# Pacing the gathers of returned expert rows in the last layer by one pair of tiles or one small clear each

### What does this kernel compute?

```python
logits = xt @ gate_w.T + gate_b
probs = sigmoid(logits)
w, idx = top_k(probs, 2)
w = w / (sum(w, -1) + 1e-08)
ge = sum(one_hot(idx, 6) * w[..., None], axis=1)
for e in range(6):
    h = silu(xt @ ew1[e].T) * (xt @ ew3[e].T)
    y = y + ge[:, e:e + 1] * (h @ ew2[e].T)
z = silu(xt @ fc1.T) * (xt @ fc2.T) @ fc3.T
x = x + s * silu(y + z)          # s: output of the layer's attention
```

### Which lines change?

Each of the 64 gathers gets a wait ahead of it. A counter begins, for each set, at the number of pairs that hold the set plus 3, or where it stands if that is more; while it is under 40, the gather waits until that many pairs are saved, and the counter goes up by one. From there on, each gather follows a memset of a 128x256 f32 tile that nobody reads, and waits for its end. Counted out: the 16 gathers of the first set wait for 14 to 29 saved pairs, the first 10 of the second set for 30 to 39, and the other 14 and all 24 of the third set follow a memset each.

```diff
+        idle = mem.sb("l3x_idle", [P, 2 * P])
...
-                def bring(b):
-                    for k, to in enumerate((st.g, st.xn)):
-                        pool.indirect_dma_start(to[:, b, :], None, r.made[0:r.tiles_of(r.set_of(b)).stop * r.TILE, :],
-                                                bass.IndirectOffsetOnAxis(r.slot[:, k, b:b + 1], 0)).then_inc(returned[b // GB], 16)
-
+                def bring(b, k, to):
+                    pool.indirect_dma_start(to[:, b, :], None, r.made[0:r.tiles_of(r.set_of(b)).stop * r.TILE, :],
+                                            bass.IndirectOffsetOnAxis(r.slot[:, k, b:b + 1], 0)).then_inc(returned[b // GB], 16)
+
+                link = Chain(pool, pool_step)
+                asked = 0
                 for s in r.sets:
                     for n in range(RING):
                         pool.wait_ge(stored[n], 16 * len(range(n, stored_by[s], RING)))
                     pool.wait_ge(sent_sems[s], 32 * r.size[s])
+                    asked = max(asked, stored_by[s] + 3)
                     for b in range(BLK)[r.blocks(s)]:
-                        bring(b)
+                        for k, to in enumerate((st.g, st.xn)):
+                            if asked < PAIRS:
+                                pool.wait_ge(y_saved, asked)
+                                asked += 1
+                            else:
+                                link(pool.memset(idle[:, :], 0.0))
+                            bring(b, k, to)
```

More of the change, by code:

```diff
@@ L4176, in last_experts @@
         names = ["turned", "xt_saved", "w_copied", "h1_ready", "h3_ready", "act_ready", "hidden_ready", "y_ready", "y_saved", "part_ready",
-                 "total_ready", "gate_ready", "gated", "combined", "kept"]
+                 "total_ready", "gate_ready", "gated", "combined", "kept", "pool_step"]
         with phase(nc, ["l3x_" + n for n in names], spent=list(spent) + loaded + stored) as (block, _, sems):
             (turned, xt_saved, w_copied, h1_ready, h3_ready, act_ready, hidden_ready, y_ready, y_saved, part_ready, total_ready, gate_ready,
-             gated, combined, kept) = sems
+             gated, combined, kept, pool_step) = sems
             def tiles_of(dram, i):
```

### What did one profiled run look like?

One profiled execution on the slowest core, in us unless ns is written; L12 is line 12 of the kernel. 1 busy time (PEld: TensorE's weight loads), 2 busy tenths in 40 slices (PEclk: granted clock), 3 DMA queues, 4 the chain that ended last, 5 costly groups with the idle time before them and its releaser, 6 DMA issues. The chain is left out here.

```text
span 2199.8 us, 47278 instructions
## 1 busy us (share of the span) xinstructions
PE 1833.5 (83%) x17809; PEld 1340.6 (61%) x17809; DVE 1371.5 (62%) x3466; ACT 1104.0 (50%) x2885; POOL 906.2 (41%) x988
## 2 busy tenths in 40 slices
PE   6899999878558556988679969689999999998754
PEld 4656666666458555555465536566767777776752
DVE  6768888574225365566268852168888777776426
ACT  7757777412025344222254345266666767765431
POOL 4159500134432353037552262633335656643244
PEclk9689999887678766999865579899999999999877
DMA  4270200021115313412420024530000000000432
GB/s 156 43 32 2 36 6 2 18 65 31 33 48 165 98 47 86 137 19 38 113 75 2 22 64 96 97 130 1 1 1 11 17 17 16 17 8 15 123 98 72
DMA packets 182542, 113.35 MB, mean 52 GB/s; under 512 B 72208, under 2 KB 167344, under 8 KB 181680
## 3 DMA queue, kind: packets, MB, share of 16 engines
q1 hardware_dynamic: 161568, 83.71, 15.1%
q0 software_dynamic: 19456, 25.45, 5.4%
q10 hardware_dynamic: 1296, 1.19, 0.2%
HBM read 56.29 MB, written 54.00 MB: 50 GB/s over the span
## 5 line engine op out<-in xcount | busy, mean ns | idle before, releaser
L3858 ACT ACTIVATE l_prob<-l_ps,l_neg_max 128x128 f32<-128x128 f32 (+1 forms) x512 | 208.2, 419 | 0.4 <-DVE l_neg_max L4009 0.4
L2415 DVE TENSOR_REDUCE l0a_peak<-l0a_ps 128x2 f32<-128x512 f32 x256 | 167.7, 686 | 57.6 <-PE l0a_ps L2282 55.8
L3702 POOL TENSOR_TENSOR l_prob<-l_prob,l_total 128x256 f32<-128x256 f32 x128 | 77.8, 607 | 293.1 <-DVE l_total L4015 293.1
L2372 ACT ACTIVATE l0a_prob<-l0a_pst 128x512 f32<-128x512 f32 x256 | 139.0, 596 | 79.7 <-PE l0a_pst L2287 79.0
L2282 PE MATMUL l0a_ps<-l0a_qk 32*128 32x256 f32 x1024 | 151.7, 412 | 5.9 <-DVE l0a_peak L2415 4.5
L2287 PE MATMUL l0a_pst<-l0a_qk 32*128 32x256 f32 x1024 | 147.0, 403 | 0.2 <-ACT l0a_prob L2372 0.2
L4021 DVE COPY l_prob_t<-l_pt 128x768 f32<-128x768 f32 x128 | 122.5, 957 | 33.2 <-PE l_pt L3788 33.2
L3703 POOL TENSOR_TENSOR l_prob<-l_prob,l_total 128x512 f32<-128x512 f32 x128 | 132.4, 1034 | 0.0
L2282 PEld LDWEIGHTS l0a_ps<-l0a_qk 32*128 32x128 f32 x1024 | 96.4, 191 | 49.8 <-issue 43.2
L4005 DVE TENSOR_TENSOR l_ps<-l_ps,future 128x512 f32<-128x512 f32 x128 | 89.4, 698 | 45.3 <-PE l_ps L3778 45.3
L3788 PE MATMUL l_pt<-ident,l_prob 128*128 128x128 f32 x768 | 104.9, 273 | 0.0
(11 more groups left out here) (617 smaller groups left out, 5072.9 us busy)
## 6 DMA issues: line engine op xcount, KB each, us to landing
l0x_rows<-l0x_sent SPq DMA_DIRECT2D x43, 128.0 KB
l0x_made<-l0x_y SPq DMA_DIRECT2D x43, 128.0 KB
l0x_sent<-zero SPq DMA_DIRECT2D x21, 256.0 KB, 3.4
l3x_sent<-zero SPq DMA_DIRECT2D x20, 256.0 KB, 3.7
l3x_rows<-l3x_sent SPq DMA_DIRECT2D x40, 128.0 KB
l3x_made<-l3x_y SPq DMA_DIRECT2D x40, 128.0 KB
l_band<-zero SPq DMA_DIRECT2D x16, 272.0 KB, 6.6
l0f_weights<-in_L_ffn_W_dram SPq DMA_DIRECT2D x4, 1024.0 KB, 12.4
```

Of the source, the lines that this page charges most:

```text
L2372: act.activation(prob[:, (n // 2) % 2, 2 * (n % 2) + j, :, :].rearrange("p t s -> p (t s)"), pst[(2 * n + j) % 3][:, :, :].rearrange("p t ...
L2415: dve.tensor_reduce(to, ps[(2 * m + j) % 3][:, :, :], AX.X, ALU.max, negate=True).then_inc(max_ready, 1)
L3858: act.activation(prob[:, m % 4, h, cols], ps[m % 2][:, h, cols], ACT.Exp, bias=neg_max[:, m % 4, h, t:t + 1], accum_out=total[:, m % 4, h, ...
```

### How long did it take before?

| | |
|---|---|
| timed runs, median (lowest to highest) | 2026.46 us (2022.25 to 2026.62) |
| profiled execution, span | 2199.8 us |
| PE, DVE, ACT, POOL busy | 83%, 62%, 50%, 41% |
| mean granted TensorE clock | 0.860 |
| indirect (software dynamic) DMA queue | 19456 packets, 25.45 MB, 5.4% of 16 engines |
| gathers in the stage, first and last start | 2055.7 and 2178.1 us |

### Did it help?

Change in run time: +0.73%.

The change makes the kernel slower: 2042.45 us, median of 4 runs (2038.86 to 2045.93), against 2024.36 us for the kernel before in the same comparison (4 runs, 2019.28 to 2026.62). The medians differ by 18.1 us. The ratio of the runs is 1.0073, with a 95% interval from 1.0047 to 1.0099: a loss of 14.8 us, between 9.5 and 20.0.

The account below looks back on a forecast made before the run. TensorE bounds quiet stretches, about 1.55 us a pair; beside back-to-back gathers everything stands still. 2026.5 plus 28 us for the longer gather tail, less a little for real stalls, gives 2052 us, range 2001 to 2061.

Parts of the forecast that it names:

- The step that the standstills belonged to the trace: Beside GpSimd's gathers: most stalls, 26 us in the second set, some 15 first, 12 at the end, come from tracing.
- The step that the last group's sums wait for the last gather, so that the gathers are the path to the end: Behind the last pair: the last group's sums wait for the last gather, costing 28 us on the end-setting path.
- The rival that pacing removes real standstills, at 2001 us: Beside gathers: stalls real in timed runs, pacing removes them; 53 us saved, 28 spent; faster by over 0.2% 0.33.
- The step that sized the tail before: Behind the last saved pair, kernel before: 24 gathers, the last issued 33 us behind that pair.
- The step that priced a gather with its clear at 1.65 us: Behind the last pair: a memset of some 0.31 us and two handshakes take a gather from 1.28 to about 1.65 us.

### Why the direction of the prediction was right and its size was not

**The main cause.** GpSimd's row of gathers behind the last pair of tiles sets the end of the kernel, before and after, and the change makes it longer. The kernel after takes 2042.45 us, the one before 2024.36. From the last saved pair to the last issued gather it is 41.3 us in a second, undisturbed trace of the kernel before and 59.9 us after, 18.6 us more; the end follows 10.8 us after the start of the last gather in both. The timed medians differ by 18.1 us; by the ratio of 1.0073 it is 14.8 us (9.5 to 20.0).

**The two parts of the cause.** Behind the last pair there are 37 gathers instead of 31, as the gathers that wait for one more pair start 1.56 us apart, a pair's time, instead of 1.25; and each of the 37 follows a clear, so that they start 1.60 us apart on average ((2030.23 - 1972.50) / 36) instead of 1.32 ((2008.60 - 1968.91) / 30). Six more gathers at 1.32 us make 7.9 us, and 37 times 0.28 us make 10.4. Kernels with one part each bear this out. The waits for a pair without the clears took 2032.85 us: they cost 7.3 us of that distance in the trace, and 6.9 us in time by the ratio to before. The clears without the waits took 2037.91 us: 11.9 and 12.1 us. Together that is 19.2 us in the traces, against 18.6 for both parts at once, and 19.0 by the ratios, against 14.8 (9.5 to 20.0).

**The step that the standstills belonged to the trace: right.** The forecast took most of the idle time beside the gathers, some 53 us, for a product of the tracing, because the traced execution was 173 us longer than the timed ones. The kernel before, traced again, took 2021.15 us with a span of 2019.4, TensorE was busy for 23.00 of 23.00 us beside 18 gathers, and the waits without a cause (41.1 us on one line of an earlier stage in the first trace) were gone everywhere. The forecast still took a little, about 2.5 us, off the loss for stalls that are real; there were none, and that this brought its 2052 us nearer to the measured time is luck. They belonged to that one execution rather than to tracing as such: no other trace and no timed run showed them. What disturbed it is not known.

**The step that the last group's sums wait for the last gather, so that the gathers are the path to the end: right, but the trace at hand did not show it.** In the first, disturbed trace of before, VectorE was so late that the last sums began 12.4 us after the last gather had been issued (by 2179.05):

```profile
2191.47 1.12 DVE L4356 SCALAR_TENSOR_TENSOR l3x_part_sum<-ffn_out,l3r_weight,l3x_py 128x128 f32<-128x128 f32 x4
```

There the end came 21.7 us after the last gather's start, and the gathers had time to spare. In the undisturbed trace it came 10.8 us after, and there was none.

**The rival that pacing removes real standstills, at 2001 us: wrong.** There was nothing to remove. The saves of the 40 pairs span 61.1 us with the gathers back to back and 61.0 us with one gather a pair.

**The step that sized the tail before: missed, and it carries most of the error.** The forecast distrusted the disturbed trace for its standstills but took from it that the last gather is issued 33 us behind the last saved pair. While the other engines stood still, GpSimd went on and caught up: the last of the second set's gathers was issued 20.8 us before the last pair was saved (at 2146.07).

```profile
2124.32 0.94 POOL L4394 DMA_INDIRECT xn_tok<-l3x_made,l3r_slot  x1 [0.30 <-issue]
```

Undisturbed, the second set's gathers begin at 1947.42 us, 20.8 us ahead of the end of the last save at 1968.21. At 1.25 us each the 24 of them need 30 us, so 7 are still to come when the last pair is saved, and it is 31 gathers and 41.3 us behind the last pair, where the forecast had 24 and 33. That is 8.3 of the 9.4 us by which the forecast loss of 28 us exceeds the traced 18.6. The other 1.1 us are in the row after: 59.9 us, where 61 were forecast.

**The step that priced a gather with its clear at 1.65 us: nearly right.** The clear took 0.33 us where 0.31 was interpolated, but the handshakes cost next to nothing: the clear begins as the gather's issue ends, and 0.27 us follow it where 0.30 us lay idle before. So the regular step is 1.55 us, 0.30 more than without. Some gathers took longer to issue, up to 1.66 us, which brought the mean to 1.60 and the tail to 59.9 us, against 61 in the forecast.

**The transfers set no pace.** From its start to its landing the last gather took 2.46 us before, 2.42 after, 2.57 with the waits alone and 2.44 with the clears alone. The Trainium skill, "DMA: Bandwidth & Descriptors", section "Anatomy of one DMA — SWDGE (gpsimd) path", puts the fixed part of such a DMA at about 2.0 us, most of it the confirmation that the data has landed; the trace agrees in size, with 2.42 to 2.57 us in all for 128 rows, but no run here shows how the time divides. As most gathers start 1.25 or 1.55 us apart, these transfers overlap, and only the last one's is on the path.

### What carries over to other kernels?

Before an idle stretch of a trace is repaired, set the trace's span beside the timed runs; where the span is much longer, trace the same kernel again, and take from the disturbed trace neither the stalls nor the distances between engines, since an engine that went on while others stood still looks earlier than it is. Where a queue of small DMAs on one engine outlasts the work that it overlaps, its length behind that work sets the end: here every gather pushed behind the last pair cost its 1.25 us or more, and every clear between two gathers 0.30 us. Pacing by a producer's progress pays only if the producer is held up, and here it was not.

### What did the runs show of the hardware that was not expected?

- A 128x256 f32 clear chained by a semaphore between two gathers adds 0.30 us to their distance of 1.25 us although it takes 0.33 us, because the 0.30 us gap that lies between gathers anyway shrinks to 0.27 behind it.
- Back-to-back gathers of 128 rows did not slow a loop that moved 193 GB/s beside them: TensorE was busy for 23.00 of 23.00 us. The Trainium skill, "SBUF — State Buffer", section "🔬 SBUF: two separate sides", warns that an fp32 copy from SBUF to SBUF on VectorE, in a mode that uses two ports, keeps GpSimd from the port pair that it needs to write descriptors. The pair loop makes two such copies of 128x384 for each pair, and the gathers beside them in the second trace of before took at most 1.07 us to issue against 0.94 at the least, so the effect here is 0.13 us on a gather at most; no run shows in which mode the copies ran.
- The longest issues fell elsewhere, behind the pair loop, where VectorE multiplied and added two 128x512 operands in SBUF. The timeline of the kernel after:

```profile
2021.79 1.66 POOL L4394 DMA_INDIRECT ffn_out<-l3x_made,l3r_slot  x1 [0.27 <-POOL l3x_idle L4410]
2021.94 0.68 DVE L4371 TENSOR_TENSOR l3x_gate<-l3x_gate,mixer_out 128x512 f32<-128x512 f32 x1
...
2022.66 0.69 DVE L4373 TENSOR_TENSOR x_tok<-x_tok,l3x_gate 128x512 f32<-128x512 f32 x1
```

  The gather took 0.71 us more than its usual 0.95, as long as one of the two instructions. In the four undisturbed traces 21 of the 256 gathers took 1.19 to 1.66 us, and all of them met such an instruction near their start: 17 (1.19 to 1.40 us) began 0.11 to 0.33 us after one had begun, 4 (1.62 to 1.66 us) began 0.11 to 0.15 us before one. The other gathers that ran beside one began at least 0.48 us after its begin or at least 0.20 us ahead of it, and took at most 1.03 us. The same skill page, section "Who interferes with whom", has it that a VectorE instruction with two SBUF inputs contends with a GpSimd one that reads SBUF, and the gather reads its row numbers (`l3r_slot`) there; the timing agrees. The section also infers that such an instruction does not hold up the writing of descriptors; here the issue as a whole was longer, and no run took apart which part of it waited.
